# ScalarE's square roots in a fused attention and mixture-of-experts layer, replaced in two ways

**Profile.** One profiled execution on the slowest core, in us unless ns is written; L12 is line 12 of the kernel. 1 busy time (PEld: TensorE's weight loads), 2 busy tenths in 40 slices (PEclk: granted clock), 3 DMA queues, 4 the chain that ended last, 5 costly groups with the idle time before them and its releaser, 6 DMA issues.

```text
span 1768.1 us, 26485 instructions
## 1 busy us (share of the span) xinstructions
PE 1626.4 (92%) x8992; PEld 1105.3 (63%) x8992; DVE 903.0 (51%) x2080; ACT 830.5 (47%) x1017; POOL 572.2 (32%) x829
## 2 busy tenths in 40 slices
PE   5989999899898899988988899999999999999887
PEld 4753347633476334763336777778888888888775
DVE  5875339953399433894447657562212212212356
ACT  2567745577455775557764333332222222222354
POOL 0004420144300443005444343554344434434100
PEclk9989999999999999999999999999999999999998
DMA  9210000400003000032016354434897887785697
GB/s 361 68 48 1 0 1 1 87 10 0 2 1 84 13 0 0 1 84 54 10 30 170 140 187 150 161 140 154 244 232 203 221 243 202 201 266 131 167 250 173
DMA packets 89052, 198.57 MB, mean 112 GB/s; under 512 B 13055, under 2 KB 13183, under 8 KB 87024
## 3 DMA queue, kind: packets, MB, share of 16 engines
q1 hardware_dynamic: 61424, 135.52, 22.3%
q0 software_dynamic: 27520, 61.61, 17.0%
HBM read 130.25 MB, written 77.79 MB: 118 GB/s over the span
## 4 chain that ended last, share of the span: by engine, by line
PE 58%; DVE 20%; issue 8%; ACT 7%; DMA 5%; POOL 1%; SPq 0%; DVEq 0%; ACTq 0%; POOLq 0%
PE ps_att L448 13%; PE ps_att L423 7%; PE ps_ffn L69 6%; PE ps_ffn L71 6%; PE ps_ffn L70 6%; PE ps_ffn L1344 6%; DMA acc<-y,tok_tab 3%; PE ps_ffn L1355 3%; ACT probs L512 3%; DVE ss L697 2%; PE ps_att L69 2%; PE ps_att L461 2%; PE ps_att L71 2%; PE ps_att L70 2%; DVE stats_f L1507 1%
## 5 line engine op out<-in xcount | busy, mean ns | idle before, releaser
L512 ACT ACTIVATE probs<-ps_att,tau_sb 128x1024 f32<-128x1024 f32 (+1 forms) x320 | 339.0, 1116 | 118.3 <-PE ps_att L423 117.9
L335 POOL TENSOR_TENSOR probs<-probs,tri 128x128 f32<-128x128 f32 x512 | 227.0, 467 | 369.8 <-ACT probs L512 367.9
L448 PE MATMUL ps_att<-probs,v_now 128*33 128x512 f32 (+3 forms) x1536 | 282.7, 497 | 0.4
L796 DVE COPY sums<-ps_att 33x512 f32<-33x512 f32 x128 | 87.9, 687 | 223.5 <-PE ps_att L448 221.5
L423 PE MATMUL ps_att<-qT,kT 128*128 (+4 forms) x768 | 166.8, 338 | 32.8 <-ACT probs L512 24.5
L69 PE MATMUL ps_ffn<-hT_now,weights 128*128 128x512 f32 x384 | 174.5, 454 | 15.6 <-DVE prod_sh L1542 10.1
L1172 POOL DMA_INDIRECT tok<-pair,cell x128 | 134.2, 1048 | 128.3 <-DVE cell L1599 91.7
L448 PEld LDWEIGHTS ps_att<-probs,v_now 128*33 128x33 f32 x1536 | 77.2, 112 | 154.5 <-issue 128.4
L69 PE MATMUL ps_att<-weights,hT_hi 128*128 128x512 f32 x384 | 164.5, 428 | 7.9 <-issue 5.3
L1216 POOL DMA_INDIRECT acc<-y,tok_tab x64 | 101.3, 1582 | 214.8 <-DMA acc<-y,tok_tab 150.3
L423 PEld LDWEIGHTS ps_att<-qT,kT 128*128 (+1 forms) x768 | 62.3, 99 | 165.8 <-issue 108.4
(11 more groups left out here) (190 smaller groups left out, 2867.4 us busy)
## 6 DMA issues: line engine op xcount, KB each, us to landing
w_gu<-in_L_ffn_Wg SPq DMA_DIRECT2D x64, 256.0 KB, 3.0
w_gu<-in_L_ffn_Wu SPq DMA_DIRECT2D x64, 256.0 KB, 3.4
w_d<-in_L_ffn_Wd SPq DMA_DIRECT2D x64, 256.0 KB, 4.2
hT<-hT_route SPq DMA_DIRECT2D x7, 2048.0 KB
hT_now<-hT POOLq DMA_DIRECT2D x7, 2048.0 KB, 11.0
xb<-in_L_attn_x SPq DMA_DIRECT2D x4, 2048.0 KB, 11.0
out<-att POOLq DMA_DIRECT2D x16, 512.0 KB, 6.0
h<-h_sh SPq DMA_DIRECT2D x8, 1024.0 KB, 5.2
```

Of the source, the lines that this page charges most:

```text
L335: last = pool.tensor_tensor(block_at, block_at, tri[:], ALU.mult)
L448: last = pe.matmul(ps[s * ODD:s * ODD + VW, BANK_SUM + f, col:col + n * P], v_now[:, slot, s, kb, :], probs[:, (2 * g + s) % GROUPS, at:at ...
L512: act.activation(probs[:, i % GROUPS, 0:width], ps[:, (i % 2) * GB:(i % 2 + 1) * GB, :].rearrange("p a b -> p (a b)")[:, 0:width], ACT.Exp ...
L796: dve.tensor_copy(sums[rows, f * BANK:(f + 1) * BANK], ps[rows, BANK_SUM + f, :]).then_inc(sums_done, 1)
```

**Old kernel.**

- median of 3 runs: 1769.26 us (1762.76 to 1774.24)
- the profiled execution: 1769.8 us, its span 1768.1 us
- TensorE (PE): 1626.4 us busy, 92%
- VectorE (DVE): 903.0 us busy, 51%
- ScalarE (ACT): 830.5 us busy, 47%
- GpSimd (POOL): 572.2 us busy, 32%
- the chain that ended last: PE 58%, DVE 20%, issue 8%, ACT 7%, DMA 5%

**Task.**

```python
def _layernorm(x, axis=-1, eps=1e-05):
    m = jnp.mean(x, axis=axis, keepdims=True)
    v = jnp.var(x, axis=axis, keepdims=True)
    return (x - m) / jnp.sqrt(v + eps)

def _l2norm(v):
    return v / (jnp.linalg.norm(v, axis=-1, keepdims=True) + 1e-8)

# x: (4, 1024, 512) float32, 16 heads of 32
def attn(x, wq, wk, wv, tau, nu):
    q, k, v = (heads(x @ w.T) for w in (wq, wk, wv))
    q, k, v = (_l2norm(q), _l2norm(k), _l2norm(v))
    scores = jnp.einsum('bhqd,bhkd->bhqk', q, k) * tau[0]
    p = softmax(where(causal, scores, -inf))
    return merge(jnp.einsum('bhqk,bhkd->bhqd', p, v)) * nu[0]

def ffn(x, ...):
    logits = x @ Wr + router_bias
    # top 4 of 64 experts, at most 128 tokens for each expert
    h = silu(xb @ Wg) * (xb @ Wu);  yb = h @ Wd        # for each expert
    hs = silu(x @ Sg) * (x @ Su);   out = out + hs @ Sd  # two shared experts
    return out

x = x + _layernorm(attn(_layernorm(x), wq, wk, wv, tau, nu))
x = x + _layernorm(ffn(_layernorm(x), Wr, router_bias, Wg, Wu, Wd, Sg, Su, Sd))
```

**Patch.** In attention each square root becomes a logarithm followed by the exponential of half of it, with a semaphore between the two. In routing and in the sums of the first seven groups the square root on ScalarE is dropped: VectorE guesses the inverse root from the bits of the variance and makes three Newton steps, thirteen linked instructions in all. The four tiles of the last group keep their square root on ScalarE.

```diff
+RSQRT_STEPS = 13
+
+def rsqrt_by_bits(steps, var, out, ve, work):
+    dve = steps.eng
+    dve_done = steps.n
+    steps.link(dve.tensor_scalar(ve, var, LN_EPS, None, ALU.add))
+    steps.link(dve.tensor_scalar(work.bitcast(U32), ve.bitcast(U32), 1, None, ALU.logical_shift_right))
+    steps.link(dve.tensor_scalar(out.bitcast(U32), work.bitcast(U32), -1.0, float(0x5F3759DF), ALU.mult, ALU.add))
+    factor = 1.0
+    for _ in range(3):
+        steps.link(dve.tensor_tensor(work, out, out, ALU.mult))
+        steps.link(dve.tensor_tensor(work, work, ve, ALU.mult))
+        steps.link(dve.scalar_tensor_tensor(out, work, -3.0 * factor ** 2, out, ALU.add, ALU.mult))
+        factor *= -2.0 * factor ** 2
+    steps.link(dve.tensor_scalar(out, out, 1.0 / factor, None, ALU.mult))
+    assert steps.n - dve_done == RSQRT_STEPS
...
         def scalar(act):          # attention
+            def sqrt(out, x, by_ln, done, n):
+                act.activation(out, x, ACT.Ln).then_inc(by_ln, 1)
+                act.wait_ge(by_ln, n)
+                act.activation(out, out, ACT.Exp, scale=0.5).then_inc(done, 1)
+
             def ln_sqrt(n, b):
                 act.wait_ge(ln_ve[n], b + 1)
-                act.activation(root[:, n, :], ve[:, n, :], ACT.Sqrt).then_inc(ln_root[n], 1)
+                sqrt(root[:, n, :], ve[:, n, :], act_ln[n], ln_root[n], b + 1)
...
-                        act.activation(nrm[:, heads], ss[:, heads], ACT.Sqrt).then_inc(nrm_ready, 1)
+                        sqrt(nrm[:, heads], ss[:, heads], act_qkv, nrm_ready, b * TB + t + 1)
...
-                        act.activation(nrm[:, QK:], ss[:, QK:], ACT.Sqrt).then_inc(nrmv_ready, 1)
+                        sqrt(nrm[:, QK:], ss[:, QK:], act_v, nrmv_ready, b + 1)
...
         def scalar(act):          # routing, experts, sums
-                for r in group_at(k, ROOT):
-                    ln_sqrt(r - 1)
...
-                for c in sums_at(k, 5):
-                    ln_sqrt(LAST + c)
...
             def ln_stats(n, tiles):
...
-                dve.tensor_scalar(ve[:], mv[:, :, 1], LN_EPS, None, ALU.add).then_inc(ln_ve, 1)
+                if n >= 2 * LAST:
+                    dve.tensor_scalar(ve[:], mv[:, :, 1], LN_EPS, None, ALU.add).then_inc(ln_ve, 1)
 
             def ln_rstd(n):
-                steps = Steps(dve, dve_ln, n, LN_STEPS)
+                steps = ln_steps(n)
                 steps.n = 2
-                dve.wait_ge(ln_root, n + 1)
+                if n < 2 * LAST:
+                    rsqrt_by_bits(steps, mv[:, :, 1], rstd[:], ve[:], root[:])
+                    return
+                dve.wait_ge(ln_root, n - 2 * LAST + 1)
                 newton_sqrt(steps, ve[:], root[:], rstd[:])
```

More of the change, by code:

```diff
@@ L245, in attention_programs @@
         norm_ready, tau_ready = sem("norm_ready"), sem("tau_ready")
+        act_qkv, act_v, act_ln = sem("act_qkv"), sem("act_v"), two("act_ln")
         dve_setup, dve_x, dve_qkv, dve_head, dve_att = (
@@ L913, in ffn_programs @@
     r_at = [-21] + [R0 + R_EVERY * (g - 1) for g in range(1, NG)]
-    STATS, ROOT, NORM, TRANS, PARTS_AT, LOGITS, PICKS_AT, EXPS, PLACES = 0, 4, 5, 14, 22, 24, 25, 30, 34
+    STATS, NORM, TRANS, PARTS_AT, LOGITS, PICKS_AT, EXPS, PLACES = 0, 5, 14, 22, 24, 25, 30, 34
     E0 = r_at[LAST] + PLACES + 60
@@ L1386, in hi_weights, with ln_sqrt @@
                 act.copy(PARTS[n][2], raw_of(n)).then_inc(raw_hi, 1)
-            def ln_sqrt(n):
-                act.wait_ge(ln_ve, n + 1)
+            def ln_sqrt(t):
+                act.wait_ge(ln_ve, t + 1)
                 act.activation(root[:], ve[:], ACT.Sqrt).then_inc(ln_root, 1)
@@ L1487, in scalar @@
                 if g == LAST and u > HC and j == 5:
-                    ln_sqrt(2 * LAST + u - HC - 1)
+                    ln_sqrt(u - HC - 1)
                 if g == LAST and u > HC and j == 6:
                     normalise(LAST + u - HC, TAIL[u - HC - 1])
-            ln_sqrt(2 * LAST + GT - 1)
+            ln_sqrt(GT - 1)
             normalise(LAST + GT, TAIL[-1])
@@ L1501, in lo_weights, with ln_steps @@
                 dve.tensor_tensor(PARTS[n][3], raw_of(n), PARTS[n][2].bitcast(F32), ALU.subtract).then_inc(raw_lo, 1)
+            def ln_steps(n):
+                steps = Steps(dve, dve_ln)
+                steps.base = n * LN_STEPS + min(n, 2 * LAST) * (2 + RSQRT_STEPS - LN_STEPS)
+                return steps
             def ln_stats(n, tiles):
-                steps = Steps(dve, dve_ln, n, LN_STEPS)
+                steps = ln_steps(n)
                 for t, tile in enumerate(tiles):
```

**Estimate beforehand.** Bounds taken: TensorE, ScalarE's exponentials close behind, in pairs; VectorE's waits for roots in projections; the VectorE-ScalarE chain in sums. Terms -8 + 2.5 + 3 gave about -2.5 us, one or two more possible: 1765 us, 8 in 10 within 1750 to 1780.

**Effect.** The edit cost 4.1% of the run time.

The changed kernel takes 1836.63 us (median of 4 runs, 1833.6 to 1844.03) against 1766.04 us for the kernel before on the same chip: 1.041 times as long, with a 95% interval of 1.0383 to 1.0437. Its profiled execution took 1844.03 us, with a span of 1842.3 us. Of the 8 executions of one kernel further down (a load per tile in idle time) one took 2044.71 us at a granted clock of 0.745, where every other execution here had 0.959 or more, and its ratio leaves that one out.

A forecast was written before the change was run, and what follows sets the result against it.

The forecast's parts named there:

- that side: Whole kernel: slower by over 1%, chance 0.13; within 1% had 0.74 and faster by over 1% 0.13.
- that logarithm and exponential share one table: Attention's roots: if one table serves both, both loads go, about 2 us per batch, 8 us in all.
- The price of the other side: Attention, if the tables differ: two loads per root, over 40 times 2.6 us, half in VectorE's way; near 1820 us.
- VectorE waited for 8 of 32 roots, so a longer root costs 2.5 us: Projections: root grows about 0.3 us by one operation and a semaphore; VectorE waited only 8 times of 32; about 2.5 us.
- The pairs of heads: 8 us to gain: Pairs of heads: both table loads go, two short operations vanish in ScalarE's slack; about 2 us per batch, 8 us.
- Routing and sums: 3 us slower forecast: Thirteen VectorE steps cost 8 us among the sums, mostly hidden in routing; dropped gate-table loads return 5 us; net 3 slower.

**Why the prediction was wrong.**

The forecast was 1765 us, no change, within 1750 to 1780 us; the kernel took 1836.63 us, and the chance given to that side was 0.13.

- **The step that failed: that logarithm and exponential share one table.** The sum of 1765 us stood on that condition, and no row of the kernel before bore on it: the rows showed the square root and the exponential fetching tables from each other, and nothing of where the logarithm's would come from. The trace of the changed kernel shows 45 loads ahead of the logarithm and 45 ahead of the exponential, 115 us of ScalarE, where attention had 17 loads. These loads are the main cause of the loss. With one table that holds both functions loaded by hand, and everything else of the change in place, the kernel took 1764.72 us, the same as before (ratio 0.9995, 0.9983 to 1.0008), and attention by the traces 918.5 us instead of 989.7 us. So such a table exists, and the loads placed automatically didn't keep it in place; which tables they fetched the trace doesn't show.
- The Trainium skill, on the page "ScalarE: Activation LUTs", section "Table sets: the hidden batching unit", names a set that holds exponential and logarithm and gives a single load for the one after the other. With the hand-loaded table the trace agrees (no load between them); with automatic loads it shows 90 and differs. In the Trainium skill, on the page "ScalarE activation tables: per-element evaluation and per-set limits", section "Table sets in the compiler and the runtime", loads are placed block by block, by the longest run that a set serves. By that rule one set would have served a logarithm and the exponential right behind it, and the load between them in each of the 45 roots of this trace differs from it.
- **The price of the other side: near 1820 us forecast, 1836.63 us measured.** The forecast counted over 40 roots at 2.6 us, half of it in VectorE's way. With the table loaded by hand and one load put back between logarithm and exponential of each root, the kernel took 1812.08 us, 47.4 us more than without that load. The second load, ahead of the logarithm, is about another 24 us in attention by the traces, so some 70 of the 115 us came through. The half was too little because in an ordinary tile nothing hides the load between logarithm and exponential: VectorE stands 1.33 us for it and the tile grows from 10.8 to 12.1 us. The same load moved to ScalarE's idle time, one in each tile, cost 0.6 us in all, within the noise. So in the projections it is not ScalarE's busy time that costs, but what stands between the sum of squares and VectorE's next step. The forecast had no term for TensorE's clock either: in attention it stood at 1.2 GHz, half of 2.4 GHz, for 95.6 us in the changed kernel, 68.3 us with the one load inside each root and 64.9 us before (added up from the granted clock in the traces). The 27 us between the first two can have cost at most half of that, 14 of the 24 us, which is an estimate from the two levels; how much they did cost was not measured.
- **VectorE waited for 8 of 32 roots, so a longer root costs 2.5 us.** That was a reading of the slack, and it holds for a short root: with the table loaded by hand the waits are 5.1 us, 8 times, where they were 3.0 us, and the projections take 3 to 6 us more by the traces (433.9 us against 430.8 with the square root put back in attention and 427.5 before, two kernels with the same instructions there). It doesn't hold for a root 1.28 us longer: what hid the root was one operation of 0.69 us on VectorE. Beyond that each wait goes into the tile's time one for one, and VectorE waited 36 times, 54.8 us.
- **The pairs of heads: 8 us to gain.** Right in size where its condition is met: with the table loaded by hand the pairs took 484.6 us, 9.8 us less than the 494.4 us before and 6.5 us less than the 491.1 us with the square root put back in attention. In the changed kernel that condition is not met: the pairs have two loads as before plus one more operation, and took 6.4 us more. The operation added is 0.21 us in each batch. What differs beyond it is TensorE's clock: in the pairs it stood at 1.2 GHz for 41 us, where it was 24 us before, and by the two levels that is worth up to 8.5 us, an estimate. It fell behind the wait at this root in all four batches, and the next five products of scores took 1.89 us where five took 0.82 us ahead of the wait (second batch):

```profile
410.79 0.82 PE L445 MATMUL ps_att<-qT,kT 128*128 x5
...
418.04 1.89 PE L445 MATMUL ps_att<-qT,kT 128*128 x5
```

Before, with a wait of 2.19 us, the clock fell at this place in two of the four batches, and with the square root put back in attention in none, so it is not shown that a wait of this length brings the fall.
- **Routing and sums: 3 us slower forecast, 6.1 us measured** with the square root put back in attention, so that only VectorE's thirteen steps in routing and sums are left (ratio 1.0038, 1.0022 to 1.0055). Thirteen linked steps take 2.6 us, as forecast (one such layer norm's steps run from 1814.94 to 1817.50 us). A term left out: the square root that remains for the last group's tiles now has to load its own table first. This is its place in the changed kernel's timeline:

```profile
1820.69 1.28 ACT L1418 ACT_TABLE_LOAD   x1
...
1821.98 0.20 ACT L1418 ACTIVATE root_f<-ve_f 128x4 f32<-128x4 f32 x1
1822.29 0.18 DVE L98 RECIPROCAL rstd_f<-root_f 128x4 f32<-128x4 f32 x1 [2.83 <-ACT root_f L1418]
```

- VectorE waits 2.83 us for it; in the kernel before, the last sums' root had fetched the table, and VectorE waited 1.40 us at this place. The rest of the 6.1 us wasn't followed up. With tables loaded by hand the second half took 843 to 846 us instead of 852 to 853, though its thirteen steps were the same; why isn't settled. So the exact balance of 0.9995 is partly luck: small terms that happen to cancel.

**What to carry to other kernels.**

Before replacing a function on ScalarE to save table loads, find out which table each function will in fact be loaded from: count the loads of the built kernel, as two functions that one table could serve may still get a load each, and load the shared table by hand if so. A load is priced by its place: 32 loads that ran while ScalarE waited for its input cost 0.6 us in all, within the noise, and one between two dependent operations cost its full 1.28 us in every ordinary tile, whose next step waited for them. Slack read as "waited only 8 of 32 times" holds for additions that still fit behind the operation that hides the wait, here one of 0.69 us.

**What the runs showed of the hardware beyond that.**

- A switch of tables costs the load's 1.28 us and little else here: in the changed kernel the load at 305.06 us was followed by the exponential at 306.36 us, and a load inside the root lengthened an ordinary tile by 12.11 - 10.83 = 1.28 us. The Trainium skill, "ScalarE: Activation LUTs", section "What ACT_TABLE_LOAD costs", gives 1283 ns, which the rows here show too, and a drain of about 1380 ns on top, which they don't; the measurement decides.
- A load starts ahead of the wait of the operation it serves: at 303.37 us the logarithm's table was loaded while its sums of squares came only at 304.77 us. That is why the first load of an ordinary tile cost nothing.
- Two hand-written loads of the same table in direct succession left one load in the trace (32 more in place of 64; where the other was dropped isn't shown), while a load of the table already there, standing alone between two operations, took the full 1283 ns.
